# Scaling factors in PSUM, six preloaded second groups and other orders at both ends of a graph network kernel

### What is the reference?

```python
for l in range(3):                                   # first layer: three rounds of mean aggregation
    neigh = segment_sum(h[src], dst, n) * inv_deg
    h = h @ Ws_self[l] + neigh @ Ws_neigh[l] + bs[l]
    if l != 2: h = relu(h)
x = layernorm(x + h)

hs = xs @ w_in2f_s / sqrt(B);  hv = einsum('nbc,bf->nfc', xv, w_in2f_v) / sqrt(B)
s, v = hs[idx_j], hv[idx_j]                          # second layer: one row gathered per edge
Wf = ((ssp(f_ij @ W1 + b1) @ W2 + b2) * rcut_ij[:, None]).reshape(-1, F, 6)
edge = concatenate([s * ys * Wf0, (v . yv) * Wf1, s * yv * Wf2, v * ys * Wf3, ...])
agg = segment_sum(edge, idx_i, n)                    # idx_i = src, idx_j = dst
x = layernorm(x + dense(agg))
```

### What does the change do?

`scale` reads its factors from a PSUM copy in most tiles of passes two and three. Second groups are gathered ahead for tiles 0, 4, 8, 12, 16 and 20, and all 30 first-group steps come before the stage. ScalarE requests the rows of tile 0. At the start TensorE transposes the first tile ahead of the sum of chunk ends, and VectorE searches the edges after the first tile. At the end the last two output tiles have PSUM banks of their own, and ScalarE and VectorE take the last steps in another order.

```diff
-SECOND = GS * CHUNKS - 1
+SECONDS = range(0, TILES - 4, 4)
+NS = len(SECONDS)
...
+    p_scale = p_top[:, 2 * D - TILES:2 * D]
-    p_o = p_low[1]
+    p_out = [p_low[1]] * (TILES - 2) + [p_top[:, 0:D], p_mid[:, 2 * D:3 * D]]
...
+            def load_second(t):
+                s = second_step(t)
+                sp.wait_ge(s_est[s % 3], loads_of(s, 3))
+                sp.wait_ge(s_gd, 3 * (NG * (t - 2) + 1) + 3)
+                sp.dma_start(msg_slots[t % 2][:, GS:2 * GS, :],
+                             second_rows[SECONDS.index(t), :, :].rearrange("p (j k) -> p j k", j=GS)).then_inc(s_second, 16)
...
-            gather_second()
-            store_early(*steps_of[SECOND - 1])
-            store_second()
-
-            def late(n):
-
-                j, c = steps_of[SECOND + n // (FEW + 1)]
-                if n % (FEW + 1) < FEW:
-                    gather_early(j, c, (n % (FEW + 1),))
+            for t in SECONDS:
+                gather_second(t)
+                if t:
+                    store_second(t - 4)
                 else:
-                    store_early(j, c)
+                    store_early(*steps_of[-1])
+            store_second(SECONDS[-1])
...
-                for g in range(1 if t else 2, NG):
-                    n = (t - 8) * (NG - 1) + g - 1
-                    if 0 <= n < (GS * CHUNKS - SECOND) * (FEW + 1):
-                        late(n)
+                for g in range(2 if t in SECONDS else 1, NG):
...
+            pe.wait_ge(s_iota, 5)
+            transpose_x(0)
             pe.wait_ge(s_diag, 1)
             pe.matmul(p_b[0][0:EP, 0:EP], ones32[0:EP, 0:EP], diag[:, :], start=True, stop=True).then_inc(s_bcast, 1)
-            transpose_x(0)
...
             def output_t(t):
                 pe.wait_ge(s_pairs, t + 1)
-                if t:
+                if t == TILES - 2:
+                    pe.wait_ge(s_mact, 3 * (TILES - 1) + 1)
+                elif t == TILES - 1:
+                    pe.wait_ge(s_w_free, NG * TILES - 1)
+                elif t:
                     pe.wait_ge(s_oy, t)
...
             message_rows(i)
+            act.wait_ge(s_acc, AGGS)
+            for j in range(GS):
+                s = early_step(j, 0)
+                act.wait_ge(s_est[s % 3], loads_of(s, 3))
+            act.dma_start(msg_slots[0][:, 0:GS, :], early_rows[:, 0, :, 0:G].rearrange("j p k -> p j k")).then_inc(s_g[0][0], 16)
...
+                scales = p_scale if scales_in_psum(k) else row_scale[k // TILES % 2]
                 dve.tensor_tensor(a_tile[k % 3][:, lo:hi, :], a_tile[k % 3][:, lo:hi, :],
-                                  row_scale[k // TILES % 2][0:TN, lo:hi].unsqueeze(2).broadcast_to([TN, hi - lo, TN]), ALU.mult).then_inc(s_as, 1)
+                                  scales[0:TN, lo:hi].unsqueeze(2).broadcast_to([TN, hi - lo, TN]), ALU.mult).then_inc(s_as, 1)
 
+            def scales_in_psum(k):
+
+                return k > TILES and k % TILES > 1 and k not in (55, AGGS - 2, AGGS - 1)
+
+            def copy_scales(ps):
+                ch.link(dve.tensor_copy(p_scale[0:TN, :], row_scale[ps % 2][0:TN, :]))
...
                 if w == 0:
-                    first_edges()
                     dve.wait_ge(s_bias, 16)
                 row_scales(w)
                 own_part(w)
                 row_lo(w)
+                if w == 0:
+                    first_edges()
...
             output_scalars(TILES - 2)
             sum_pairs(TILES - 1)
             out_moments(TILES - 2)
+            output_scalars(TILES - 1)
             out_rows(TILES - 2)
-            output_scalars(TILES - 1)
```

More of the change, by code:

```diff
@@ L109, in gnn_kernel @@
     early_rows = nc.dram_tensor("early_rows", [GS, CHUNKS, P, FEW * G], F32).ap()
-    second_rows = nc.dram_tensor("second_rows", [P, GS * G], F32).ap()
+    second_rows = nc.dram_tensor("second_rows", [NS, P, GS * G], F32).ap()
     ident = sb("ident", [P, P])
@@ L167, in gnn_kernel @@
     e_idx = early.take(P, [TILES, GS], I32)
-    e_second = early.take(P, [GS], I32)
+    e_second = early.take(P, [NS, GS], I32)
     e_f = early.take(P, [GS, TILES])
-    e_fs = early.take(P, [GS])
+    e_fs = early.take(P, [NS, GS])
     e_max = early.take(P, [GS + 1])
@@ L174, in gnn_kernel @@
     e_need = early.take(1, [GS + 1], I32)
+    x_rows = Region(sort_sb[:, :], 7 * CH * 4).take(P, [SLOTS, G])
     tot = sb("tot", [P, BINS])
@@ L270, in gnn_kernel @@
     e_win = ereg.take(P, [TILES, GS, PAY])
-    e_swin = ereg.take(P, [GS, PAY])
+    e_swin = ereg.take(P, [NS, GS, PAY])
     treg = Region(tbuf[0][:, :], T_SIZE)
@@ L398, in gnn_kernel @@
     s_est = [sem(f"early_stored{b}") for b in range(3)]
-    s_second = sem("second_group_loaded")
+    s_second = sem("second_groups_loaded")
     s_win = [sem(f"win_loaded{b}") for b in range(3)]
@@ L454, in early_step, with second_step @@
     def early_step(j, c):
-        n = j * CHUNKS + c
-        return n + (n >= SECOND)
+        return j * CHUNKS + c
+    def second_step(t):
+        return GS * CHUNKS + SECONDS.index(t)
     def early_gathered(s):
-        return 16 * sum(GS if n == SECOND else FEW for n in range(s % 3, s + 1, 3))
+        return 16 * sum(FEW if n < GS * CHUNKS else GS for n in range(s % 3, s + 1, 3))
     def slots_gathered(t, g):
@@ L466, in slots_gathered @@
             return 16 * (t // 2 + 1)
-        return 16 * GS * (t // 2 + (0 if g == 1 and t % 2 == 0 else 1))
+        loaded = len([s for s in SECONDS if s <= t and s % 2 == t % 2]) if g == 1 else 0
+        return 16 * GS * (t // 2 + 1 - loaded)
     def node_rows(t):
@@ L748, in load_early @@
                 c, i = t // FEW, t % FEW
-                if i == 0:
+                if t == 1 or i == 0:
                     for j in range(GS):
@@ L753, in load_early @@
                 sp.dma_start(msg_slots[t % 2][:, 0:GS, :], early_rows[:, c, :, i * G:(i + 1) * G].rearrange("j p k -> p j k")).then_inc(s_g[0][t % 2], 16)
+            def load_second(t):
[4 more added lines that the diff above has]
+                             second_rows[SECONDS.index(t), :, :].rearrange("p (j k) -> p j k", j=GS)).then_inc(s_second, 16)
             sp.wait_ge(s_acc, AGGS)
             extras(sp, extra_round)
-            load_early(0)
-            sp.wait_ge(s_est[SECOND % 3], loads_of(SECOND, 3))
-            sp.dma_start(msg_slots[0][:, GS:2 * GS, :], second_rows.rearrange("p (j k) -> p j k", j=GS)).then_inc(s_second, 16)
             for t in range(TILES):
@@ L762, in _ @@
                     load_early(t + 1)
+                if t + 1 in SECONDS:
+                    load_second(t + 1)
                 if 1 <= t < TILES - 2:
@@ L851, in extra_round @@
                 wait_alone(pool, s_xl, q * 32)
+                for s in range(GS * CHUNKS + NS - 3, GS * CHUNKS + NS):
+                    pool.wait_ge(s_est[s % 3], loads_of(s, 3))
                 for j in range(SLOTS):
-                    gather(msg_slots[0], x_win, j, s_xg)
+                    gather(x_rows, x_win, j, s_xg)
                 wait_alone(pool, s_xd, q * X_DVE)
@@ L859, in _ @@
             edges_of = by_src[0:TILES * WIN, :].rearrange("(t p j) k -> p t j k", t=TILES, j=SLOTS)
-            pool.dma_start(e_swin, edges_of[:, 0, GS:2 * GS, :]).then_inc(s_ewin[0], 16)
+            few = by_src[0:4 * NS * WIN, :].rearrange("(a b p j) k -> p a b j k", a=NS, b=4, j=SLOTS)[:, :, 0, GS:2 * GS, :]
+            pool.dma_start(e_swin.rearrange("p a j k -> p a (j k)"), few.rearrange("p a j k -> p a (j k)")).then_inc(s_ewin[0], 16)
             for n, (lo, hi) in enumerate(PARTS_OF):
@@ L866, in _ @@
                 if n == 0:
-                    pool.tensor_copy(e_second, e_swin[:, :, PAY_DST].bitcast(I32)).then_inc(s_eidx, 1)
+                    pool.tensor_copy(e_second, e_swin[:, :, :, PAY_DST].bitcast(I32)).then_inc(s_eidx, 1)
                 pool.tensor_copy(e_idx[:, lo:hi, :], e_win[:, lo:hi, :, PAY_DST].bitcast(I32)).then_inc(s_eidx, 1)
@@ L873, in gather_slot, with gather_early @@
                     in_offset=bass.IndirectOffsetOnAxis(ap=idx, axis=0)).then_inc(s_eg[s % 3], 16)
-            def gather_early(j, c, some=range(FEW)):
+            def gather_early(j, c):
                 s = early_step(j, c)
-                if s >= 3 and 0 in some:
+                if s >= 3:
                     pool.wait_ge(s_est[s % 3], loads_of(s - 3, 3))
-                for i in some:
+                for i in range(FEW):
                     gather_slot(s, i, e_idx[:, c * FEW + i, j:j + 1])
@@ L885, in store_early, with gather_second, store_second @@
                 pool.dma_start(early_rows[j, c, :, :].rearrange("p (t k) -> p t k", t=FEW), e_rows[s % 3][:, 0:FEW, :]).then_inc(s_est[s % 3], 16)
-            def gather_second():
-                pool.wait_ge(s_est[SECOND % 3], loads_of(SECOND - 3, 3))
+            def gather_second(t):
+                s = second_step(t)
+                pool.wait_ge(s_est[s % 3], loads_of(s - 3, 3))
                 for j in range(GS):
[L890 to L894, removed]
```

(61 more changed lines are left out.)

### What did one profiled run look like?

The page is one execution under the profiler, slowest core; times in us unless marked ns, Lnnn a source line. Parts: engine busy times, 40 slices in busy tenths (PEclk is TensorE's granted clock), DMA queues, the critical chain, the costliest instruction groups (busy, mean ns, idle before and its releaser), DMA issues. The chain is left out here.

```text
span 1927.7 us, 23637 instructions
## 1 busy us (share of the span) xinstructions
PE 1858.2 (96%) x8451; PEld 1192.2 (62%) x8451; DVE 1265.5 (66%) x1837; ACT 592.8 (31%) x1380; POOL 1104.0 (57%) x1030
## 2 busy tenths in 40 slices
PE   7999999999999999999999999999998999999996
PEld 3455555555555555555555556666665888788885
DVE  5999989689953333333333334555553999899996
ACT  1466632200000000000000000111113888788884
POOL 4500000000068788788888785488887777777772
PEclk9999999999999999999999999999998999999998
DMA  4264545322233324333223224455554334443341
GB/s 153 98 197 168 197 153 183 122 75 90 76 100 109 93 77 140 93 103 98 86 93 99 86 86 158 151 188 195 191 197 143 92 104 113 121 111 106 109 113 44
DMA packets 127605, 236.72 MB, mean 123 GB/s; under 512 B 28533, under 2 KB 71135, under 8 KB 127484
## 3 DMA queue, kind: packets, MB, share of 16 engines
q1 hardware_dynamic: 93452, 179.50, 28.8%
q0 software_dynamic: 34032, 55.66, 10.6%
HBM read 159.94 MB, written 75.11 MB: 122 GB/s over the span
## 5 line engine op out<-in xcount | busy, mean ns | idle before, releaser
L1142 PE MATMUL low<-table,abuf 125*125 125x512 f16 x3750 | 844.0, 380 | 4.4 <-DVE abuf L1590 4.4
L1142 PEld LDWEIGHTS low<-table,abuf 125*125 125x125 bf16 x3750 | 505.3, 137 | 299.5 <-issue 27.9
L978 PE MATMUL mid<-wbuf,h_t 128*125 128x512 f32 x1200 | 556.2, 601 | 5.4 <-DVE st_out L1636 5.4
L841 POOL DMA_INDIRECT by_src<-scat_row,sort x416 | 482.8, 1161 | 126.1 <-issue 118.5
L846 POOL DMA_INDIRECT table<-msg_table,wbuf x294 | 316.2, 1075 | 92.5 <-issue 91.5
L978 PEld LDWEIGHTS mid<-wbuf,h_t 128*125 128x125 f32 x1200 | 215.6, 189 | 212.1 <-issue 200.5
L833 POOL TENSOR_TENSOR scat_row<-scat_row 128x64 f32<-128x64 f32 x26 | 16.0, 616 | 459.8 <-DVE sort L1759 459.2
L1643 DVE SCALAR_TENSOR_TENSOR y<-low,inv_deg,st_in 125x512 f32<-125x512 f32 x75 | 56.3, 750 | 317.5 <-PE low L1142 200.5
L1590 DVE TENSOR_TENSOR abuf<-abuf,row_scale 125x3125 bf16<-125x3125 bf16 (+3 forms) x84 | 256.5, 3058 | 2.4 <-DMA abuf<-adj 2.4
L1176 PE MATMUL low<-table,wbuf 128*125 128x256 f32 x900 | 215.8, 391 | 25.6 <-ACT table L1375 25.5
L1258 ACT ACTIVATE h_t<-mid 128x500 f32<-128x500 f32 x100 | 58.6, 586 | 582.1 <-PE mid L948 437.9
(11 more groups left out here) (217 smaller groups left out, 1651.1 us busy)
## 6 DMA issues: line engine op xcount, KB each, us to landing
abuf<-adj SPq DMA_DIRECT2D x75, 781.2 KB, 4.7
adj<-table SPq DMA_DIRECT2D x25, 781.2 KB, 4.5
states<-st_out SPq DMA_DIRECT2D x75, 256.0 KB, 2.0
st_in<-states SPq DMA_DIRECT2D x75, 256.0 KB, 4.8
early_rows<-sort POOLq DMA_DIRECT2D x30, 320.0 KB, 2.6
table<-early_rows SPq DMA_DIRECT2D x25, 384.0 KB, 6.5
by_src<-scat_row,sort POOLq DMA_INDIRECT x416, 2.1
by_src<-blank SPq DMA_DIRECT2D x25, 252.0 KB, 3.3
```

Source lines behind the costliest of these rows:

```text
L841: pool.indirect_dma_start(out=by_src, out_offset=bass.IndirectOffsetOnAxis(ap=place_i[:, k * PIECE + j:k * PIECE + j + 1], axis=0), in_=sc ...
L978: last = pe.matmul(to[0:TN, :], h_t[i % 2][:, k, :], weights[l % 2][:, a, k, :], start=k == 0, stop=k == KC - 1)
L1142: last = pe.matmul(p_agg[k % 2][0:TN, :], a_tile[k % 3][:, a, :], table[ps % 2][0:TN, a, h, :], start=a == 0 and h == 0, stop=a == TILES - ...
```

### What were the times without the change?

| | us |
|---|---|
| median of three runs | 1925.66 (1924.5 to 1931.8) |
| profiled execution, time / span | 1929.58 / 1927.7 |
| TensorE busy | 1858.2 (96%) |
| VectorE busy | 1265.5 (66%) |
| GpSimd busy | 1104.0 (57%) |
| ScalarE busy | 592.8 (31%) |
| chain that ended last | PE 18%, GpSimd 11%, issue 4%, VectorE 3% |

### Faster or slower?

New time over old: 1.0029, so close to no change.

The kernel after takes 1933.33 us (median of 18 runs, 1930.89 to 1935.45) against 1927.18 us of before (18 runs, 1924.5 to 1931.8). The ratio is 1.0029, with a 95% interval of 1.0021 to 1.0036: slower by 0.3%, where faster by 0.6% was forecast. The profiled spans are 1932.7 and 1927.7 us.

A forecast was written before the change was run, and what follows sets the result against it. VectorE was to set the stage's pace once preloaded groups relieved GpSimd from tile 4 on. Stage -4, start -4 and end -2.5 us were taken as 1925.7 - 11, rounded down a little to 1914 us, range 1901 to 1924.

The forecast's parts named there:

- PSUM scales free GpSimd: Pass three's prefetch: about 17 of 19 long gathers fall to 0.95 us, freeing some 41 to 45 us of GpSimd.
- The slower case: Before the stage: PSUM operand doesn't free GpSimd, 49 us stand ahead, time about 1955 us; slower was given 0.08.
- The start: Kernel start: TensorE's waits for the diagonal and first tile's own part (6.1, 5.4 us) go, part returns: -4 us.
- The stage: Message stage: later start, then VectorE sets the pace; about 6 us and 1 to 2 us come back, net -4 us.
- the late group: Message stage, group three of tile 0: waits for GpSimd and starts 3 to 6 us later than 1498.92.
- The end: Kernel end: separate banks for the last two outputs take out one wait, -2.5 us.

### Why was the prediction wrong?

**The main cause.** The kernel was forecast at 1914 us and takes 1933.3 us, 6 us more than before. The cause is a pause of TensorE at the start of pass three, worth 9.4 us, which no term of the sum had. Scales in PSUM free GpSimd in pass two as well, so its scatter of the edges ends near 1121 us, not 1183. The loads of the edge windows that wait behind it are then released by the last product of pass two, at 1173 us in place of 1188.7, together with the state, residual and count loads that the first tiles of pass three need. Between 1173 and 1190 us the DMA engines were busy for 0.93 of the time (before 0.64). SyncE asked for the first residual rows at 1175.77 (before at 1176.07), yet VectorE had them 5.7 us later than before, and the two count loads took a median of 14.3 us to land (before 7.0). TensorE waited 8.58 us (before 1.56). After that it ran at a lower granted clock for some microseconds, another 2.5 us by its products. With those loads held back until 1187 us the kernel took 1922.7 us against 1933.3; with the scatter left slow and nothing held it took 1924.2; with the scales in PSUM as the only change to the kernel before, it took 1934.3, with a wait of 6.89 us.

**The step that failed.** The forecast counted the time that PSUM scales free in the prefetch alone (the gathers of pass three, ahead of the message stage), and never asked what pass two's faster scatter would release, and beside what. The trace of before had the answer in it: the last scatter was issued only 6 us before the loads, so the loads hung on it, and the next thing they could hang on stood at the pass boundary. The Trainium skill, "DMA: Bandwidth & Descriptors", section "Queues, rings and completion order", says that each DMA engine takes turns between the queues that have work for it. That fits what the trace shows, both queues moving at once in that stretch (2.67 MB from GpSimd's, 2.70 MB from SyncE's), though no run here tells such turns from another way of sharing.

**PSUM scales free GpSimd: right.** It was forecast that 17 of the 19 long gathers of the prefetch would fall to 0.95 us, and 17 did: of 3.0 to 3.7 us before, none under or just behind a scaling with PSUM factors takes more than 1.36 us. With all scales back in SBUF the kernel took 1964.6 us, 41.9 more than with them in PSUM and the loads held. The prefetch got 35 gathers and six stores more, 49 us at the old pace without long gathers, and lasted 10.2 us longer, so about 39 us came back, against 41 to 45 forecast. The slower case that the forecast named, 1955 us if the operand did nothing, was near what the kernel with all scales in SBUF took; the slowdown that came was another one. The Trainium skill, "SBUF — State Buffer", section "SBUF: two separate sides", says that a VectorE instruction with two SBUF inputs and a GpSimd instruction that reads SBUF exclude each other for a whole instruction; the trace agrees in size: the gather lost 2.65 us to a scaling that lasts 3.41 us.

**The start: mis-sized.** A gain of 4 us was forecast from two waits of TensorE that would go: 6.1 us for the diagonal (the sum of chunk ends) and 5.4 us for the first tile's own part. In place of the first it now waits 5.96 us for its first rows, though its first product starts at 7.70 us, before at 10.15. The second went, and 7.06 us of waiting came instead at the fifth tile. VectorE's and then TensorE's timeline of the kernel after:

```profile
42.97 0.83 DVE L1509 TENSOR_TENSOR table<-abuf,thr 125x645 f32<-125x645 int32 x1 [9.78 <-DMA abuf<-src,abuf]
```

```profile
49.96 6.50 PE L989 MATMUL mid<-wbuf,h_t 128*125 128x512 f32 x8 [7.06 <-DVE st_out L1671]
```

VectorE comes to the edges' codes (L1509) ahead of the fifth tile's own part, and stands there until the edges have landed at 42.97 us; before, it began the same step at 42.52. TensorE's lead was lost there. When pass two ended, the kernel was 0.4 us ahead.

**The stage: mis-sized.** Net -4 us was forecast: group three of tile 0 starts 3 to 6 us later, and 7 to 8 us come back afterwards. The stage's own gathers were to begin 4 to 5 us later, where 49 us spent against 41 to 45 won give 4 to 8; they began 8.8 us later against the end of the passes. Group three started 5.6 us later, inside the 3 to 6 us forecast. But TensorE then came out of a wait of 9.30 us at the lower clock (12 sums in 5.46 us, in steady tiles 2.75; the granted clock was 0.50 from 1517 to 1523 us), and by the third tile the delay was 8.1 us. The steady tiles gave back 8.4 us: VectorE is busy at 96.8% from 1600 to 1700 us, before 90.9%. So the size that was off is the price of the late group, 8.1 us. Net -0.3 us.

**The end: right in kind, larger.** From the start of the last tile's last sums to the end took 17.0 us (before 20.8), so 3.8 us won against 2.5 forecast. Of these, 1.6 us are the 12 sums themselves, at a higher clock (2.83 us in place of 4.45), which the forecast didn't name.

The terms add up by the two profiles: -0.4 at the start, +9.4 at the boundary, -0.3 in the stage and -3.8 at the end are +4.9 us, and the spans differ by 5.0. The forecast's own terms, -4, -4 and -2.5, are -10.5, which it gave as 11. Without the pause, too, this gain was about twice what came: with the loads held back the kernel was 5.5 us faster than before (1922.7 against 1928.2).

### What carries over to other kernels?

When an engine off the critical path is made faster, list every transfer that waited for it and find what will release each one now; a load that hung on a slow engine may have been staggered by it, and can be staggered again with one wait. Work that is moved ahead of a stage has a deadline at the stage's first tile, and a few microseconds late there cost more than their length, as TensorE comes out of the wait at a lower clock.

### What did the runs show that was not expected?

- A wait at the pass boundary that grew by 7.0 us (from 1.56 to 8.58) cost 9.4 us: behind it the granted clock was 0.55 over ten microseconds, and eight products took 3.62 us in place of 1.89.
- In one stretch of 17 us, 2.7 MB on GpSimd's queue beside SyncE's loads doubled the time to landing of SyncE's counts (7.0 to 14.3 us), while the rate rose from 213 to 316 GB/s.
- Freeing about 40 us of GpSimd in the prefetch, and some 60 us in the scatter of pass two, made the kernel slower by 0.3% when nothing else was changed (1934.3 us against 1928.2).
